# A GRU on 8 cores: the first four tiles of inputs taken one by one at the start

**Profile.** The page is one execution under the profiler, slowest core; times in us unless marked ns, Lnnn a source line. Parts: engine busy times, 40 slices in busy tenths (PEclk is TensorE's granted clock), DMA queues, the critical chain, the costliest instruction groups (busy, mean ns, idle before and its releaser), DMA issues.

```text
span 358.2 us, 6908 instructions; the slowest of 8 cores (357.0 to 358.2 us)
## 1 busy us (share of the span) xinstructions
PE 347.0 (97%) x2343; PEld 280.5 (78%) x2343; DVE 223.2 (62%) x820; ACT 151.6 (42%) x656; POOL 96.4 (27%) x113
## 2 busy tenths in 40 slices
PE   8999999999999999999999999999999999999994
PEld 6787787877888778787788778877878778887773
DVE  2466666666666666666666666666666666666664
ACT  1344444444444444444444444444444444444444
POOL 5332332322323223232232322323323223232100
PEclk9999999999999999999999999999999999999998
DMA  5100000000000000000000000000000000000000
GB/s 76 38 16 23 24 16 23 15 25 22 18 22 19 19 25 15 24 22 19 22 16 22 24 16 24 16 24 23 16 22 15 25 22 18 22 19 21 16 0 4
DMA packets 4179, 7.57 MB, mean 21 GB/s; under 512 B 2288, under 2 KB 2544, under 8 KB 4144
## 3 DMA queue, kind: packets, MB, share of 16 engines
q0 software_dynamic: 3200, 6.56, 6.3%
q1 hardware_dynamic: 800, 0.57, 1.1%
q10 hardware_dynamic: 144, 0.00, 0.0%
HBM read 7.10 MB, written 0.03 MB: 20 GB/s over the span
## 4 chain that ended last, share of the span: by engine, by line
PE 87%; ACT 4%; DVE 4%; issue 2%; DMA 1%; POOL 1%; ACTq 0%; POOLq 0%
PE bank L274 21%; PE bank L283 14%; PE bank L269 13%; PE bank L285 13%; PE bank L280 13%; PE bank L255 9%; ACT z L362 4%; DVE zh L428 4%; PE bank L248 3%; PE bank L263 2%; POOL x L228 1%; DMA x<-emb,row 1%; DMA items_sb<-items 1%; ACT L371 0%; ACTq L55 0%
## 5 line engine op out<-in xcount | busy, mean ns | idle before, releaser
L228 POOL DMA_INDIRECT x<-emb,row x100 | 94.5, 945 | 237.8 <-DVE h L436 234.6
L420 DVE TENSOR_TENSOR_SCAN bank<-gated,bank 128x128 f32<-128x128 f32 x200 | 85.8, 429 | 111.7 <-ACT gated L360 106.4
L360 ACT ACTIVATE gated<-bank 128x64 f32<-128x64 f32 x200 | 46.4, 232 | 142.0 <-PE bank L280 141.1
L274 PEld LDWEIGHTS bank<-zh,U_sb 128*128 128x128 f32 x398 | 59.2, 188 | 57.4 <-DVE zh L428 57.4
L269 PE MATMUL bank<-xT,W_sb 128*128 128x256 f32 x300 | 97.2, 407 | 0.6 <-ACT xT L346 0.6
L274 PE MATMUL bank<-zh,U_sb 128*128 128x64 f32 x398 | 85.2, 296 | 5.2 <-DVE zh L428 0.7
L283 PE MATMUL bank<-h,U_sb 128*128 128x64 f32 x398 | 84.0, 293 | 0.0
L280 PE MATMUL bank<-nzc,minus_U 128*128 128x64 f32 x398 | 77.3, 276 | 0.0
L285 PE MATMUL bank<-h,U_sb 128*128 128x64 f32 x398 | 76.9, 275 | 0.0
L362 ACT ACTIVATE z<-bank 128x64 f32<-128x64 f32 x200 | 45.0, 225 | 50.2 <-PE bank L285 49.7
L285 PEld LDWEIGHTS bank<-h,U_sb 128*128 128x128 f32 x398 | 60.4, 192 | 0.0
(11 more groups left out here) (50 smaller groups left out, 75.1 us busy)
## 6 DMA issues: line engine op xcount, KB each, us to landing
x<-emb,row POOLq DMA_INDIRECT x100, 2.5
W_sb<-W SPq DMA_DIRECT2D x1, 192.0 KB, 3.2
U_sb<-U SPq DMA_DIRECT2D x1, 192.0 KB, 4.4
items_sb<-items SPq DMA_DIRECT2D x1, 50.0 KB, 2.2
Wout_sb<-Wout SPq DMA_DIRECT2D x1, 50.0 KB, 3.8
bout_sb<-bout SPq DMA_DIRECT2D x1, 50.0 KB, 4.5
probs_out<-probs SPq DMA_DIRECT2D x1, 25.0 KB, 1.8
both<-b_both ACTq DMA_DIRECT2D x1, 3.0 KB, 2.4
```

The lines of the kernel that those rows point to most:

```text
L228: pool.indirect_dma_start(x[:, q, :], None, emb, bass.IndirectOffsetOnAxis(row[:, q:q + 1], 0)).then_inc(s_x[q % GATHERS], 16)
L274: pe.matmul(step_cols(r_bank, t), gate(U_sb, 1), zh[:, :], start=False, stop=False, skip_group_check=True)
L360: act.activation(r, step_cols(r_bank, t), ACT.Sigmoid).then_inc(s_r_and_share, 1)
L420: dve.tensor_tensor_scan(scanned, gated[:, :], cand_step(t), 0.0, ALU.mult, ALU.add).then_inc(s_pre, 1)
```

**Starting point.**

| | before |
|---|---|
| time, median of 3 runs (lowest, highest) | 360.19 us (359.69, 360.37) |
| the profiled execution: its time, its span | 359.91 us, 358.2 us |
| TensorE (PE) busy | 347.0 us, 97% |
| VectorE (DVE), ScalarE (ACT), GpSimd (POOL) busy | 62%, 42%, 27% |
| row numbers ready (L388 ends) | 3.87 us |
| first four gathers start | 4.15, 5.55, 7.53, 8.76 us |
| pins made (L231, L233) | 6.49 to 7.15 us |
| minus_U (L354), its duration | at 6.97 us, 0.32 us |
| copy of the first group (L346), its duration | at 9.05 us, 0.37 us |
| reset sigmoid (L360) of steps 0, 1, 2, 3 | 10.34, 12.88, 14.59, 16.30 us |
| granted TensorE clock, mean of the core | 0.996 |

**Reference program.**

```python
x = emb[item_seq]                      # 512 x 200 items, rows of 128 floats
def step(h, inp):
    x_t, m_t = inp
    mx = x_t @ W + b_i
    mh = h @ U + b_r
    z = jax.nn.sigmoid(mx[:, :D] + mh[:, :D])
    r = jax.nn.sigmoid(mx[:, D:2 * D] + mh[:, D:2 * D])
    hh = jnp.tanh(mx[:, 2 * D:] + r * mh[:, 2 * D:])
    h_new = z * h + (1.0 - z) * hh
    h = jnp.where(m_t[:, None], h_new, h)
    return (h, None)
logits = h_last @ Wout + bout
return softmax(logits)
```

**Modification.** The pins are made before the gathers. The row numbers are computed for tiles 0 to 3 first, for the rest after the biases. Tiles 0 to 3 are turned and copied one by one; tile 0 is projected alone before the first step, tiles 1, 2 and 3 in steps 1, 2 and 3. minus_U is made after the tanh of step 0. The warm-up lots have 19 and 4 matmuls instead of 24 and 10.

```diff
--- before.py
+++ after.py
@@ -30,8 +30,8 @@
 BIASES = 4
 GATHERS = 8
 AT_ONCE = 4
-WARM_FIRST = 24
-WARM_SECOND = 10
+WARM_FIRST = 19
+WARM_SECOND = 4
 WARM_GAP = 3
 PINNED = 1.0e30
 
@@ -137,6 +137,15 @@
         def tile_cols(q):
             first = q % GROUP_TILES * P
             return slice(first, first + P)
+
+        SINGLES = 2 * GROUP_TILES
+
+        def copies_after_tile(q):
+
+            return q + 1 if q < SINGLES else SINGLES + q // GROUP_TILES - 1
+
+        def copies_after_group(g):
+            return copies_after_tile((g + 1) * GROUP_TILES - 1)
 
         def gather_after(q):
 
@@ -219,19 +228,21 @@
             pool.affine_select(out=is_part[:, :], in_=is_part[:, :], compare_op=ALU.is_ge, fill=0.0,
                                base=PARTS - 1, pattern=[[PARTS, BIASES]], channel_multiplier=-1).then_inc(s_ident, 1)
 
+            pool.memset(pins[:, :], 0.0).then_inc(s_zeroed, 1)
+            pool.wait_ge(s_zeroed, 4)
+            pool.affine_select(out=pins[:, :], in_=pins[:, :], compare_op=ALU.not_equal, fill=PINNED,
+                               base=0, pattern=[[-1, P]], channel_multiplier=1).then_inc(s_pins, 1)
+
             pool.wait_ge(s_row, ROW_STEPS)
             for q in range(TILES):
                 if q >= GATHERS:
                     pool.wait_ge(s_x[q % GATHERS], q // GATHERS * 16)
+                if q == AT_ONCE:
+                    pool.wait_ge(s_row, 2 * ROW_STEPS)
                 if q >= AT_ONCE:
                     pool.wait_ge(s_h, gather_after(q))
                 pool.indirect_dma_start(x[:, q, :], None, emb, bass.IndirectOffsetOnAxis(row[:, q:q + 1], 0)
                                         ).then_inc(s_x[q % GATHERS], 16)
-                if q == 1:
-                    pool.memset(pins[:, :], 0.0).then_inc(s_zeroed, 1)
-                    pool.wait_ge(s_zeroed, 4)
-                    pool.affine_select(out=pins[:, :], in_=pins[:, :], compare_op=ALU.not_equal, fill=PINNED,
-                                       base=0, pattern=[[-1, P]], channel_multiplier=1).then_inc(s_pins, 1)
 
         @block.tensor
         def _(pe):
@@ -243,8 +254,10 @@
             def turn(q):
 
                 pe.wait_ge(s_x[q % GATHERS], (q // GATHERS + 1) * 16)
-                if q >= GROUP_TILES:
-                    pe.wait_ge(s_xT, q // GROUP_TILES)
+                if 0 < q < SINGLES:
+                    pe.wait_ge(s_xT, copies_after_tile(q - 1))
+                elif q >= SINGLES:
+                    pe.wait_ge(s_xT, copies_after_group(q // GROUP_TILES - 1))
                 pe.matmul(turned[:, tile_cols(q)], x[:, q, :], ident[:, :], start=True, stop=True,
                           is_transpose=True, skip_group_check=True).then_inc(s_turned, 1)
 
@@ -265,8 +278,16 @@
 
             def project(cols, g, n):
 
-                pe.wait_ge(s_xT, g + 1)
+                pe.wait_ge(s_xT, copies_after_group(g))
                 return pe.matmul(cols, gate(W_sb, n), xT[g % 2][:, :], start=False, stop=False, skip_group_check=True)
+
+            def project_tile(banks, q, n):
+
+                pe.wait_ge(s_xT, copies_after_tile(q))
+                g = q // GROUP_TILES
+                cols = cand_x_group(g) if banks is c_bank else group_cols(banks, g)
+                return pe.matmul(cols[:, tile_cols(q)], gate(W_sb, n), xT[g % 2][:, tile_cols(q)],
+                                 start=False, stop=False, skip_group_check=True)
 
             def keep_share(t):
 
@@ -299,14 +320,11 @@
             pe.wait_ge(s_masked, 1)
             pe.wait_ge(s_pins, 1)
             open_banks(0)
-            for q in range(GROUP_TILES):
-                turn(q)
+            turn(0)
             pe.wait_ge(s_W, 16)
-            project(group_cols(r_bank, 0), 0, 1).then_inc(s_reset, 1)
-            project(cand_x_group(0), 0, 2).then_inc(s_r_and_share, 1)
-            project(group_cols(z_bank, 0), 0, 0).then_inc(s_update, 1)
-            for q in range(GROUP_TILES, 2 * GROUP_TILES):
-                turn(q)
+            project_tile(r_bank, 0, 1).then_inc(s_reset, 1)
+            project_tile(c_bank, 0, 2).then_inc(s_r_and_share, 1)
+            project_tile(z_bank, 0, 0).then_inc(s_update, 1)
             pe.wait_ge(s_U, 16)
             pe.wait_ge(s_minus, 1)
 
@@ -316,7 +334,22 @@
                     new_share(t)
 
                 g = t // GROUP + 1
-                if g < GROUPS:
+                if t == 0:
+                    turn(1)
+                    open_banks(1)
+                elif t < GROUP:
+                    if t < GROUP_TILES:
+                        pe.wait_ge(s_r_and_share, 2 * (t + 1))
+                    project_tile(r_bank, t, 1)
+                    if t < GROUP_TILES:
+                        pe.wait_ge(s_pre, t + 1)
+                    project_tile(c_bank, t, 2)
+                    if t < GROUP_TILES:
+                        pe.wait_ge(s_z, t + 1)
+                    project_tile(z_bank, t, 0)
+                    if t + 1 < SINGLES:
+                        turn(t + 1)
+                elif g < GROUPS:
                     if t % GROUP == 0:
                         open_banks(g)
                     else:
@@ -325,7 +358,10 @@
                         project(cols, g, n)
                 else:
                     keep_warm(WARM_GAP)
-                if g + 1 < GROUPS and t % GROUP >= GROUP - GROUP_TILES:
+                if t == GROUP - 1:
+                    turn(SINGLES)
+                    turn(SINGLES + 1)
+                elif t > GROUP and g + 1 < GROUPS and t % GROUP >= GROUP - GROUP_TILES:
                     turn((g + 1) * GROUP_TILES + t % GROUP - (GROUP - GROUP_TILES))
 
 
@@ -345,14 +381,16 @@
                 act.wait_ge(s_turned, (g + 1) * GROUP_TILES)
                 act.copy(xT[g % 2][:, :], turned).then_inc(s_xT, 1)
 
+            def copy_tile(q):
+                act.wait_ge(s_turned, q + 1)
+                act.copy(xT[q // GROUP_TILES % 2][:, tile_cols(q)], turned[:, tile_cols(q)]).then_inc(s_xT, 1)
+
             act.preload_act_table(ACT.Sigmoid)
 
             act.wait_ge(s_bias_turned, 1)
             act.copy(bias_rows[:, :], bias_bank).then_inc(s_bias_rows, 1)
 
-            act.wait_ge(s_U, 16)
-            act.mul(minus_U[:, :], gate(U_sb, 1), -1.0).then_inc(s_minus, 1)
-            copy_group(0)
+            copy_tile(0)
 
             act.wait_ge(s_gated, 1)
             for t in range(STEPS):
@@ -364,7 +402,12 @@
                 act.activation(cand, cand, ACT.Tanh).then_inc(s_tanh, 1)
 
                 g = t // GROUP + 1
-                if t % GROUP == 0 and g < GROUPS:
+                if t == 0:
+                    act.wait_ge(s_U, 16)
+                    act.mul(minus_U[:, :], gate(U_sb, 1), -1.0).then_inc(s_minus, 1)
+                if t + 1 < SINGLES:
+                    copy_tile(t + 1)
+                elif t % GROUP == 0 and g < GROUPS:
                     copy_group(g)
 
             act.wait_ge(s_top, 1)
@@ -376,17 +419,23 @@
             dve.memset(ones[:, :], 1.0).then_inc(s_ones, 1)
 
 
+            def rows(first, last, done):
+                these = slice(first, last)
+
+                dve.tensor_scalar(wrap[:, these], items_sb[:, these], 0.0, float(ITEMS), ALU.is_lt, ALU.mult
+                                  ).then_inc(s_row, 1)
+                dve.tensor_scalar(over[:, these], items_sb[:, these], float(ITEMS), copy_f[:, 0:1],
+                                  ALU.is_ge, ALU.mult).then_inc(s_row, 1)
+                dve.wait_ge(s_row, done + 1)
+                dve.scalar_tensor_tensor(out=row_f[:, these], in0=items_sb[:, these], scalar=float(ITEMS - 1),
+                                         in1=wrap[:, these], op0=ALU.min, op1=ALU.add).then_inc(s_row, 1)
+                dve.wait_ge(s_row, done + 3)
+                dve.scalar_tensor_tensor(out=row[:, these], in0=row_f[:, these], scalar=0.0, in1=over[:, these],
+                                         op0=ALU.max, op1=ALU.add).then_inc(s_row, 1)
+
+            dve.wait_ge(s_copy, 2)
             dve.wait_ge(s_items, 16)
-            dve.tensor_scalar(wrap[:, :], items_sb[:, :], 0.0, float(ITEMS), ALU.is_lt, ALU.mult).then_inc(s_row, 1)
-            dve.wait_ge(s_copy, 2)
-            dve.tensor_scalar(over[:, :], items_sb[:, :], float(ITEMS), copy_f[:, 0:1], ALU.is_ge, ALU.mult
-                              ).then_inc(s_row, 1)
-            dve.wait_ge(s_row, 1)
-            dve.scalar_tensor_tensor(out=row_f[:, :], in0=items_sb[:, :], scalar=float(ITEMS - 1), in1=wrap[:, :],
-                                     op0=ALU.min, op1=ALU.add).then_inc(s_row, 1)
-            dve.wait_ge(s_row, 3)
-            dve.scalar_tensor_tensor(out=row[:, :], in0=row_f[:, :], scalar=0.0, in1=over[:, :],
-                                     op0=ALU.max, op1=ALU.add).then_inc(s_row, 1)
+            rows(0, AT_ONCE, 0)
             dve.tensor_scalar(masked[:, :], items_sb[:, :], 0.0, None, ALU.is_equal).then_inc(s_masked, 1)
 
 
@@ -409,6 +458,8 @@
```

(2 more changed lines are left out.)

**Predicted.** Later steps keep a 1.715 us rhythm, so only the moment it begins counts. The second sigmoid comes 1.6 us earlier, steps 1 to 3 lose 0.6 us: 1.0 us earlier, 359.2 us, range 358.4 to 360.4.

**After the run.** About level: a run takes 0.43% more time than it did.

| | before | after |
|---|---|---|
| time, median of 20 runs (lowest, highest); the medians differ by 0.76% | 360.57 us (359.69, 361.79) | 363.3 us (360.29, 367.54) |
| ratio to before, 95% interval | | 1.0043 (1.0023 to 1.0063) |
| the profiled execution: its time, its span | 359.91 us, 358.2 us | 360.29 us, 358.4 us |
| cores at a mean clock under 0.99, in all runs | 0 of 200 (the runs of before beside the first four experiments) | 23 of 160, in 13 of 20 runs |
| median time of the runs that have no such core | 360.57 us (all 20; their cores are not listed) | 360.68 us (7 runs) |

The kernel became slower by 0.43%. The ratio leaves out 6 of the 20 runs after, those in which a core fell furthest behind; of the 14 that it keeps, 7 have a core at a clock under 0.99 and take 363.55 us in the median, the other 7 take 360.68 us.

What follows compares the result with a forecast made beforehand.

Steps and rivals of the forecast that it cites:

- this very way: TensorE idle over a microsecond before minus_U, clock falls or stays low: 361.6 us; slower by over 0.2% had chance 0.12.
- the sum of the likeliest case: Start of the kernel: second sigmoid 1.6 us ahead, minus 0.6 us lost in steps 1 to 3, 1.0 us earlier.
- The other half of that sentence: Start of TensorE: the idle stretch lowers the clock after a shorter warm-up, some six steps costing 0.4 us more each.
- later steps keep their code: Steps after the first eight of 200: unchanged, one every 1.715 us, 343 us of the span; only their beginning moves.
- First reset sigmoid at 8.5 us: Step 0: fewer warm-up matmuls and 128 columns instead of 256 bring it from 10.34 us to 8.5 us.
- no longer bind: Gathers at the start: they run 1.2 us earlier and stop holding back the sigmoids; before, the last landed at 11.26 us.
- Second sigmoid 2.8 us after the first: Step 1: waiting for minus_U after the first tanh makes the distance 2.8 us instead of 2.54, so 11.3 us.
- Loss of 0.3, 0.1 and 0.2 us in steps 1 to 3: Steps 1 to 3: projections plus turns overfill a gap holding 0.76 us; step 1 also waits for scan and z; 0.6 us.
- Projections of 128 columns at 0.73 us for three: TensorE in steps 1 to 3: three projections take about 0.73 us, against 0.49 us for one of 256 columns.

Runs made afterwards that it cites:

- the first four experiments: Changed kernel with idle stretches filled (360.51 us), with the warm-up of before (366.87 us), with minus_U early (360.25 us), with one more VectorE instruction (362.38 us).

**Why the prediction was wrong.**

Forecast: 359.2 us, faster. Measured: 363.3 us in the median of 20 runs against 360.57 us, slower by 0.76% between the medians and by 0.43% (0.23 to 0.63%) in the ratio.

**The main cause is TensorE's clock.** In the profiled execution the changed kernel leaves TensorE idle for 0.6 to 1.4 us ahead of the first turn on six of eight cores, and on all for 0.9 to 1.15 us ahead of the second, where it waits for minus_U; from 6 to 11 us it is busy for 2.3 to 3.7 us instead of 3.9 to 4.5 us. In 13 of 20 runs one or more cores, 23 of 160 in all, show a mean granted clock of 0.977 to 0.989 and end mostly 3 to 7 us later. The 7 runs without such a core take 360.68 us, so 2.6 of the 2.7 us between the two medians come with the low clock. No low core of the changed kernel was traced. In the same kernel with one more VectorE instruction, which has a low core in 7 of 10 runs, a traced low core had its granted clock at 0.50, which is 1.2 GHz, from about 11 to 17 us, after TensorE had been busy for 1.9 of the 4 us before; its first three steps took 2.9 us more than those of a core beside it. With the idle stretches filled by matmuls that nobody uses, 1 of 80 cores was low and the kernel took 360.51 us; with minus_U made ahead of the first copy, 0 of 80 and 360.25 us. What decides which core falls in a run stays open. The Trainium skill, page "TensorE: Matmul & The Clock Gate", section "What's actually happening", says that the default state is throttled and activity releases it. The traces of the four low cores seen agree: 0.50 comes after a stretch with little work, and 1.00 again while TensorE works through.

The prediction named this very way, an idle stretch ahead of minus_U after a shorter warm-up, with 0.4 us more for each of six steps and 361.6 us in all. The step that failed is its weight: slower was given a chance of 0.12, and the sum of the likeliest case priced the idle stretches as waits only, with no term for the clock; the runs show 2.6 us for that term in the median. Eight cores can fall, and the slowest counts: 23 of 160 cores is 14%, but 13 of 20 runs. The other half of that sentence was wrong: the shorter warm-up is not what is needed for the drop, since with the 24 and 10 matmuls of before put back 16 of 48 cores were low, and with the short one kept and minus_U early none.

**The sum for undisturbed cores missed a term.** Even the 7 runs without a low core took 360.68 us, not 359.2 us. The forecast was 1.0 us gained by the end of the first steps. On the mean of the cores it was 0.40 us, and then 0.85 us went in four steps, 64 apart, in which the new state h comes 0.2 to 0.25 us late on VectorE behind nzc, the product (z-1)\*tanh. The prediction said that later steps keep their code, so nothing can change there. They do keep it, but the instructions put in ahead of the loop shift its place in the stream: with one more instruction on VectorE the late steps vanish and cores that are not low end 1.0 us earlier (357.0 instead of 358.0 us), and five more in the kernel before bring them into it, in the same steps. The Trainium skill, page "Runtime: NRT & Kernel Launch", section "Instruction fetch mechanics", says that each engine's instructions are streamed in blocks by DMA and that the cost of crossing a boundary is mostly hidden. The rigid distance of 64 steps agrees with blocks. The pause here costs 0.19 to 0.25 us ahead of h, and after one more instruction no step shows it. That the pause is the arrival of a block, and that it hides or not by the instruction that it meets, is argued from this, not shown.

**The terms of the start, one by one.**
- First reset sigmoid at 8.5 us: it came at 8.99 us on the core of the profile and at 9.02 us in the mean. The banks opened at 6.06 us, before the 6.4 us of the forecast; what failed is that the gathers run 1.2 us earlier and "no longer bind". The third and fourth start 1.3 us earlier, but the first, which tile 0 needs, starts at 3.61 us instead of 4.15 us, and it binds: the turn of tile 0 starts between 7.4 and 8.1 us, on five of eight cores when its gather lands.
- Second sigmoid 2.8 us after the first: 2.8 us on seven cores, 3.04 us on the slowest one. The distance was right, but with the late first sigmoid it came at 11.84 us in the mean instead of 11.3 us. With minus_U early the distance is 1.71 us.
- Loss of 0.3, 0.1 and 0.2 us in steps 1 to 3: step 1 takes 2.0 us instead of 1.715 us on every core, as said. The next two together lose 0.1 to 0.4 us. The size was right, with a spread between cores that comes from ScalarE's copy of tile 3, which on four cores starts 0.5 to 0.7 us later than its turn allows.
- Projections of 128 columns at 0.73 us for three: 0.72 us. Right.

**The account.** Undisturbed: 0.88 us gained at the second sigmoid, 0.48 us lost by step 4, 0.92 us lost to step 199, four late h being 0.85 us of it; together 0.5 us later on the mean of the profiled cores. Disturbed: 3 to 7 us on one core in seven. With the idle stretches filled and one more VectorE instruction the same change takes 359.84 us (ratio 0.9988, 0.9975 to 1.0002, so a gain is not shown). Of the 4.1 us between 363.3 and 359.2 us the two missing terms together are thus worth about 3.5 us; most of the rest is the start, 0.40 us ahead by step 4 instead of 1.0 us.

**What to carry to other kernels.**

A start-up change that takes waiting out of one engine must be read for what it leaves to TensorE: on eight cores a drop of the clock that hits one core in seven hits most runs, and it costs 3 us where the change was to win one. So look at the clock of every core in many runs, not at the one profile, in which it may be absent; and either fill an idle stretch or move the wait (here one small ScalarE operation) out of it. When a long unrolled loop has its critical step on an engine, compare the distance of its operations over the whole span after any edit ahead of it: here a late operation at a rigid distance went away with one dummy instruction.

**What the runs showed of the hardware.**

- The granted clock had fallen to 0.50 by about 11 us although TensorE was never idle for more than 0.9 us at a stretch (changed kernel with one more VectorE instruction, core 3) or 2.0 us (with the long warm-up, core 7). It stayed there for 6 and 13 us, in which TensorE worked nearly without a pause. A core with equally little work stayed at 1.00: core 5 of that first kernel, 2.63 us busy from 6 to 11 us, where core 3 of the same execution with 2.77 us fell.
- At the low clock a step takes 3.2 to 3.4 us instead of 1.7 to 2.0 us (steps 1 to 3, long warm-up, core 7).
- VectorE's pauses lie exactly 64 steps apart, 0.25 us the first and 0.19 us the others, on all cores of the changed kernel. How many instructions a step has there, waits among them, could not be read from the trace.
- In the changed kernel and those made from it ScalarE started a copy or a sigmoid late, by 0.5 to 0.7 us on cores 0 to 3 of the changed kernel, by 0.3 to 1.6 us on cores 4 to 7 with the long warm-up and by 1.0 to 1.5 us on cores 4 to 7 with minus_U early, between 8 and 16 us. The cause stays open; it was not tried.
